# First graph layer: 14 of 830 gathered items are brought row by row by SyncE

## What was changed

Items 56, 112, ..., 784 (14 of them) are left out of GpSimd's list. SyncE reads their row numbers from a list in SBUF, eight at a time, into registers, and issues one DMA of 1 KB for each of the 128 rows, into two buffers of their own. A part of eight rows is due every third item, from 64 items ahead of the item's turn; the stores of merged rows lie between the parts. VectorE makes the list of row numbers (one more operation ahead of the loop) and sets the ones columns of the two buffers. TensorE waits for the item's rows on its own semaphore. The ring stays at 12 buffers, which GpSimd's 816 items share. The other hunks shift the semaphore counts by one.

```diff
+FETCHED = list(range(56, 800, 56))
+POOLED = [i for i in range(ITEMS) if i not in FETCHED]
+ROWS_A_LOAD = 8
+PARTS_A_CHUNK = P // ROWS_A_LOAD
+def fetch_time(at, part):
+    return max(0, at - 64 + 3 * part)
...
+    fetched = rec_space[:, 2 * EC + NGRP:2 * EC + NGRP + 2 * AW].rearrange("p (n a) -> p n a", a=AW)
+    fetch_list = wt[:, :].bitcast(I32)
...
+            if f:
+                v.tensor_scalar(fetch_list.rearrange("p (j e) -> p j e", e=P), runs[:, :, :, f], float(T * P - 1), None,
+                                ALU.min).then_inc(fields_out_v, 1)
...
         for i in range(ITEMS):
             m.wait_ge(hots_in, i // HOTS + 1)
-            m.wait_ge(ring_in[i % RING], 16 * (i // RING + 1))
+            if i in FETCHED:
+                k = FETCHED.index(i)
+                m.wait_ge(fetched_in[k % 2], EDGES + rows_fetched(k))
+                row = fetched[:, k % 2, :]
+            else:
+                k = POOLED.index(i)
+                m.wait_ge(ring_in[k % RING], 16 * (k // RING + 1))
+                row = ring[:, k % RING, 0:AW]
...
-        for i in range(ITEMS):
-            if i >= RING and i % 4 == 0:
-                g.wait_ge(sum_made, min(ITEMS, i + 4) - RING)
-            g.indirect_dma_start(ring[:, i % RING, 0:D], None, table,
+        for k, i in enumerate(POOLED):
+            if k >= RING and k % 4 == 0:
+                g.wait_ge(sum_made, POOLED[min(len(POOLED), k + 4) - RING - 1] + 1)
+            g.indirect_dma_start(ring[:, k % RING, 0:D], None, table,
...
+    def fetch_rows_sync(k, part):
+        i = FETCHED[k]
+        if k >= 2 and part == 0:
+            y.wait_ge(sum_made, FETCHED[k - 2] + 1)
+        lane = part * ROWS_A_LOAD
+        at = i // P * P + lane
+        rows = reg_values(ENG.SP, fetch_list[i % P:i % P + 1, at:at + ROWS_A_LOAD], T * P - 1)
+        for e in range(ROWS_A_LOAD):
+            y.dma_start(fetched[lane + e:lane + e + 1, k % 2, 0:D], tab[0][ds(rows[e], 1), :]).then_inc(fetched_in[k % 2], 16)
...
+    KEEP_LAG = MERGE_LAG + 3
+    def beside_first_sync(i):
+        for k, at in enumerate(FETCHED):
+            for part in range(PARTS_A_CHUNK):
+                if fetch_time(at, part) == i:
+                    fetch_rows_sync(k, part)
+        for n in group_ends_due(i - KEEP_LAG):
+            keep_rows_sync(n)
...
+        vs.then(v.memset(fetched[:, :, D:AW], 1.0))
...
-        keep_rows_sync()
+        y.wait_ge(table_written, TABLE)
+        y.wait_ge(fields_out_v, 3)
+        for i in range(ITEMS + KEEP_LAG):
+            beside_first_sync(i)
```

More of the change, by code:

```diff
@@ L368, in build @@
     same_set = sem("same_column_set")
-    dst_loaded, next_loaded, src_loaded, w_loaded = [sem(f"edge_{k}_loaded") for k in ("dst", "next", "src", "weight")]
+    dst_loaded, next_loaded, src_loaded, w_loaded = [sem(f"edge_{k}_loaded") for k in (
+        "dst_then_fetched_rows0", "next_then_fetched_rows1", "src", "weight")]
+    fetched_in = [dst_loaded, next_loaded]
     records_made, ready0, fall_known = sem("records_made"), sem("positions_begun"), sem("fall_known")
@@ L387, in ring_loads @@
             return NGRP if k == RING else len(range(k - RING - 1, NGRP, 3))
-        return ((len(range(k, ITEMS, RING)) + len(range(k % NG, SLOTS0, NG)) if l else 0)
+        return ((len(range(k, len(POOLED), RING)) + len(range(k % NG, SLOTS0, NG)) if l else 0)
                 + (len(range(k, CH, RING2)) if l == 2 else 0))
@@ L783, in take_items_vector @@
                     v.tensor_scalar(gidx[:, cols], read, float(T * P - 1), None, ALU.min).then_inc(fields_out_v, 1)
-        v.wait_ge(fields_out_v, 4)
+            if f:
+                v.tensor_scalar(fetch_list.rearrange("p (j e) -> p j e", e=P), runs[:, :, :, f], float(T * P - 1), None,
+                                ALU.min).then_inc(fields_out_v, 1)
+        v.wait_ge(fields_out_v, 5)
     def take_items_tensor(n):
@@ L811, in take_chunks_vector @@
             v.tensor_copy(gidx_c[:, cols], bank[6 + j // 4][:, 0:cols.stop - cols.start]).then_inc(fields_out_v, 1)
-        v.wait_ge(fields_out_v, 6)
+        v.wait_ge(fields_out_v, 7)
         v.tensor_scalar(gidx_c, gidx_c, 7, 1, ALU.arith_shift_right, ALU.logical_shift_left).then_inc(fields_out_v, 1)
@@ L817, in take_records_tensor @@
             m.wait_ge(runs_in, 32 * IJ)
-            m.wait_ge(fields_out_v, 6)
+            m.wait_ge(fields_out_v, 7)
         else:
             m.wait_ge(local_made, 3)
-            m.wait_ge(fields_out_v, 9)
+            m.wait_ge(fields_out_v, 10)
         for j in range(IJ):
@@ L837, in take_records_vector @@
             v.tensor_copy(gidx[:, cols], bank[6 + j // 4][:, 0:cols.stop - cols.start]).then_inc(fields_out_v, 1)
-        v.wait_ge(fields_out_v, 9)
+        v.wait_ge(fields_out_v, 10)
         vs.then(v.tensor_scalar(local_int, gidx[:, :], P - 1, None, ALU.bitwise_and))
@@ L841, in take_records_vector @@
         v.tensor_copy(dloc[:, :], local_int).then_inc(fields_out_v, 1)
-        v.wait_ge(fields_out_v, 11)
+        v.wait_ge(fields_out_v, 12)
     def one_hots(b):
@@ L908, in aggregate_tensor, with rows_fetched @@
             m.matmul(sum_bank(0, i)[:, 0:AW], lhsT=hot1[:, i % (2 * HOTS), :],
-                     rhs=ring[:, i % RING, 0:AW], start=True, stop=True).then_inc(sum_made, 1)
+                     rhs=row, start=True, stop=True).then_inc(sum_made, 1)
             beside(i)
     def aggregate_gpsimd(table):
-        g.wait_ge(fields_out_v, 2)
+        g.wait_ge(fields_out_v, 3)
         g.wait_ge(turned, 2)
         g.wait_ge(table_written, TABLE)
-        for i in range(ITEMS):
-            if i >= RING and i % 4 == 0:
-                g.wait_ge(sum_made, min(ITEMS, i + 4) - RING)
-            g.indirect_dma_start(ring[:, i % RING, 0:D], None, table,
-                                 IndirectOffsetOnAxis(ap=gidx[:, i:i + 1], axis=0)).then_inc(ring_in[i % RING], 16)
+        for k, i in enumerate(POOLED):
+            if k >= RING and k % 4 == 0:
+                g.wait_ge(sum_made, POOLED[min(len(POOLED), k + 4) - RING - 1] + 1)
+            g.indirect_dma_start(ring[:, k % RING, 0:D], None, table,
+                                 IndirectOffsetOnAxis(ap=gidx[:, i:i + 1], axis=0)).then_inc(ring_in[k % RING], 16)
+    def rows_fetched(k):
+        return 16 * P * (k // 2 + 1)
+    def fetch_rows_sync(k, part):
[7 more added lines that the diff above has]
+            y.dma_start(fetched[lane + e:lane + e + 1, k % 2, 0:D], tab[0][ds(rows[e], 1), :]).then_inc(fetched_in[k % 2], 16)
     def ring2_loaded(c):
@@ L957, in second_aggregate_gpsimd @@
     def second_aggregate_gpsimd(when):
-        g.wait_ge(fields_out_v, 10)
+        g.wait_ge(fields_out_v, 11)
         g.wait_ge(turned, 5)
@@ L1316, in beside_first_tensor, with keep_rows_sync @@
             sum_spread(b)
[L1319 to L1324, removed]
+    def keep_rows_sync(n):
+        y.wait_ge(rows_merged, n + 1)
+        if n:
+            y.wait_ge(rows_kept, 16 * n)
+        y.dma_start(kept_d[n], merged_rows[:, n % 2, :]).then_inc(rows_kept, 16)
+    KEEP_LAG = MERGE_LAG + 3
[6 more added lines that the diff above has]
+            keep_rows_sync(n)
     def late_row_in(n):
@@ L1947, in slot_loads @@
     def slot_loads(i):
-        return 16 * (len(range(i % NG, ITEMS, RING)) + i // NG + 1)
+        return 16 * (len(range(i % NG, len(POOLED), RING)) + i // NG + 1)
     def token_loads(i):
-        return 16 * (len(range(NG + i % NG, ITEMS, RING)) + i // NG + 1)
+        return 16 * (len(range(NG + i % NG, len(POOLED), RING)) + i // NG + 1)
     def gather_hidden(i):
```

## The computation

```python
def _L0_gnn_ref(features, src, dst, W_src, gamma, beta):
    feat_src = (features @ W_src).reshape(n, HEADS, HEAD_DIM)
    msgs = feat_src[src]
    sums = jax.ops.segment_sum(msgs, dst, num_segments=n)
    deg = jax.ops.segment_sum(ones(msgs.shape[0]), dst, num_segments=n)
    rst = sums / jnp.maximum(deg, 1.0)[:, None, None] + features...
    x = (x - mean) * jax.lax.rsqrt(var + BN_EPS) * gamma + beta    # batch norm of rst
    return jax.nn.relu(x)
...
x = x + _L0_gnn_ref(_layernorm(x, axis=-1), src, dst, ...)
x = x + _L0_ffn_ref(...)      # 8 experts, one chosen
x = x + _L1_gnn_ref(...)      # weighted graph layer by src, then an MLP
x = x + _L1_ffn_ref(...)      # 8 experts, two chosen
```

## Baseline

| what | value |
|---|---|
| time, median of three | 3717.97 us |
| the profiled execution: its own time, its span in the trace | 3721.28 us, 3719.5 us |
| mean granted TensorE clock | 0.871 of full speed |
| busy over the whole span: PE, DVE, POOL, ACT | 76%, 64%, 57%, 36% |
| 600 to 800 us (200 us): PE, DVE, POOL, ACT busy | 151.27, 156.35, 125.73, 119.36 us |
| the same stretch: mean busy share of the DMA engines, rate | 0.32, 91 GB/s |
| building of one-hot matrices, eight items, 128x1024, L851: mean of one | 1214 ns |

### Its profile

One profiled execution on the slowest core, in us unless ns is written; L12 is line 12 of the kernel. 1 busy time (PEld: TensorE's weight loads), 2 busy tenths in 40 slices (PEclk: granted clock), 3 DMA queues, 4 the chain that ended last, 5 costly groups with the idle time before them and its releaser, 6 DMA issues.

```text
span 3719.5 us, 51012 instructions
## 1 busy us (share of the span) xinstructions
PE 2837.8 (76%) x13585; PEld 2156.7 (58%) x13585; DVE 2379.9 (64%) x6208; ACT 1320.5 (36%) x3355; POOL 2135.5 (57%) x2137
## 2 busy tenths in 40 slices
PE   7667776877888778997798466666666666689999
PEld 5344444666666664555687344444444544479998
DVE  6676786787878777655566455656565555654443
ACT  6334555666666554441111001111111101134554
POOL 2666666666666644402554666666666666346666
PEclk9888888899889889998899677777887788799999
DMA  6333333333333335533454443433344343323443
GB/s 196 90 91 89 86 88 93 89 92 93 91 91 93 92 91 158 159 141 122 152 175 141 125 118 108 121 111 117 116 118 118 113 120 116 91 47 61 68 67 60
DMA packets 207902, 400.42 MB, mean 108 GB/s; under 512 B 47637, under 2 KB 131182, under 8 KB 207360
## 3 DMA queue, kind: packets, MB, share of 16 engines
q0 software_dynamic: 122656, 297.70, 30.4%
q1 hardware_dynamic: 83136, 97.49, 8.0%
q10 hardware_dynamic: 1824, 1.84, 0.2%
HBM read 311.61 MB, written 88.96 MB: 108 GB/s over the span
## 4 chain that ended last, share of the span: by engine, by line
PE 47%; DVE 18%; another core or an unknown queue 16%; issue 14%; ACT 2%; DVEq 2%; POOL 0%; DMA 0%; ACTq 0%; POOLq 0%
DVE acc_or_weights L870 7%; PE bank L908 6%; PE bank L2486 5%; PE bank L2495 5%; PE bank L951 5%; PE bank L2069 5%; PE bank L1769 5%; PE bank L1532 4%; PE bank L1222 2%; PE bank L2235 2%; PE bank L1305 2%; PE bank L2266 1%; PE bank L1409 1%; DVE normed L1183 1%
## 5 line engine op out<-in xcount | busy, mean ns | idle before, releaser
L870 DVE TENSOR_TENSOR acc_or_weights<-bank,acc_or_weights 128x257 f32 (+1 forms) x1660 | 700.5, 422 | 723.4 <-remote 465.5
L919 POOL DMA_INDIRECT ring_or_weights<-gather_table,item_other_node x830 | 797.6, 961 | 450.9 <-issue 215.9
L974 POOL DMA_INDIRECT ring_or_weights<-scaled_and_whole_rows,edge_records_by_src x782 | 745.1, 953 | 412.5 <-issue 216.3
L908 PE MATMUL bank<-ring_or_weights,normed 128*128 128x257 f32 x1660 | 564.9, 443 | 309.2 <-DVE acc_or_weights L870 181.3
L951 PE MATMUL bank<-ring_or_weights,normed 128*128 x1660 | 547.6, 467 | 245.9 <-issue 104.9
L951 PEld LDWEIGHTS bank<-ring_or_weights,normed 128*128 128x128 f32 x1660 | 350.2, 230 | 404.6 <-issue 359.4
L908 PEld LDWEIGHTS bank<-ring_or_weights,normed 128*128 128x128 f32 x1660 | 307.0, 213 | 462.3 <-issue 426.5
L858 DVE TENSOR_SCALAR normed<-iota_row,item_local_node,item_weight 128x128 f32<-128x128 f32 x830 | 286.5, 346 | 7.6 <-issue 7.6
L1286 ACT ACTIVATE acc_or_weights<-iota_row,ring_or_weights 128x128 f32<-128x128 f32 x782 | 284.9, 391 | 7.0
L2528 POOL DMA_INDIRECT out_rows<-normed x112 | 178.0, 1589 | 123.1 <-DVE normed L2403 90.1
L1222 PEld LDWEIGHTS bank<-normed 128*128 128x128 f32 x1564 | 232.3, 213 | 20.6 <-issue 3.3
(11 more groups left out here) (398 smaller groups left out, 4617.7 us busy)
## 6 DMA issues: line engine op xcount, KB each, us to landing
hidden_rows<-normed SPq DMA_DIRECT2D x49, 512.0 KB
ring_or_weights<-gather_table,item_other_node POOLq DMA_INDIRECT x830
ring_or_weights<-scaled_and_whole_rows,edge_records_by_src POOLq DMA_INDIRECT x782
acc_or_weights<-in_L_ffn_Wd SPq DMA_DIRECT2D x8, 1024.0 KB
acc_or_weights<-in_L_ffn_W SPq DMA_DIRECT2D x16, 512.0 KB
hidden_rows<-x_rows SPq DMA_DIRECT2D x7, 896.0 KB
gather_table<-normed SPq DMA_DIRECT2D x24, 258.0 KB
normed<-scaled_and_whole_rows SPq DMA_DIRECT2D x24, 256.0 KB
```

What stands on the lines that cost most here:

```text
L870: v.tensor_tensor(into, sum_bank(l, i)[:, 0:width], into, ALU.add).then_inc(added, 1)
L908: m.matmul(sum_bank(0, i)[:, 0:AW], lhsT=hot1[:, i % (2 * HOTS), :], rhs=ring[:, i % RING, 0:AW], start=True, stop=True).then_inc(sum_made, 1)
L919: g.indirect_dma_start(ring[:, i % RING, 0:D], None, table, IndirectOffsetOnAxis(ap=gidx[:, i:i + 1], axis=0)).then_inc(ring_in[i % RING], 16)
L974: g.indirect_dma_start(ring_flat[:, c % RING2 * D:(c % RING2 + 1) * D], None, tab[1], IndirectOffsetOnAxis(ap=gidx_c[:, c:c + 1], axis=0)) ...
```

## Forecast, written ahead of the run

It took no one engine to bound the first graph layer's loop: GpSimd in some stretches, VectorE with TensorE in others. 3718 us less 10 for gathers plus 1 for VectorE's operation gave 3709 us, range 3692 to 3755.

## Timing with the edit

New time over old: 1.0933, so slower.

The changed kernel took 4071.85 us (median of 10 runs, 4054.28 to 4082.4) beside 3719.51 us for the kernel before on the same chips: a ratio of 1.0933, with a 95% interval of 1.0904 to 1.0963. It is slower by some 350 us.

The account below looks back on a forecast made before the run.

Parts of the forecast that it names:

- 14 gathers fewer are worth about 10 us of their 17.6: First graph layer's loop: 14 gathers off GpSimd save at most 17.6 us, six tenths on the path, about 10 us.
- no one engine bounds the loop: First graph layer's loop: in some stretches GpSimd bounds it, in others VectorE with TensorE; 12 buffers even out little.
- 124.3 us of "remote" waits: GpSimd in the first graph layer's loop: counted within 231 us of waits for ring buffers, for TensorE's and VectorE's sums.
- bytes and DMA engines are no hindrance: Data movement: the bytes moved stay the same and the DMA engines are busy a third of the time.
- the sum: Whole kernel: 3718 us, less 10 for the gathers, plus 1 for VectorE's added operation, gives 3709 us.
- "should just keep up" with 0.66 us a row: SyncE in the loop: 128 rows in an item's 84 us; plain small DMAs took 0.24 to 0.47 us, register work extra.
- a lead of 64 items gives a margin: SyncE's rows in the loop: starting 64 items ahead of an item's turn gives a margin; no size given.
- The other side named ahead: SyncE needs 0.75 us a row, 96 us an item; TensorE held 12 us at each of 14; about 3860 us; slower 0.20.

## Afterwards

### Why the prediction was wrong

The main cause: SyncE, as the only issuer of 128 single rows an item, cannot keep up with a loop that needs an item's rows every 84 us. It took 0.86 us a row (1792 rows from 84.9 to 1626.4 us), 110 us an item, and TensorE stood up to 36 us at the items whose rows SyncE brings. Half of SyncE's time, 766 of 1541 us, went into stops, mostly of some 0.7 us each, which come about once in 3.3 of its instructions while GpSimd gathers; a row with an address from a register is three instructions, and a load of row numbers for every eight rows. With the same 1792 DMAs at fixed addresses, one instruction a row, the kernel took 3695.86 us, a ratio of 1.0006 to the kernel before; with register addresses 4071.85 us, a ratio of 1.0933.

Step by step:

- That 14 gathers fewer are worth about 10 us of their 17.6: it held. With the 14 items brought by nobody the kernel took 3679.82 us against 3692.94, 13 us less, 7 to 22 by the interval. Since that takes in 17.6 too, it does not show that no one engine bounds the loop, which the prediction concluded from the waits; it had read 124.3 us of "remote" waits as waits for ring buffers, though the profile does not name what ended them.
- That bytes and DMA engines are no hindrance: it held in the main. The row DMAs from fixed addresses and their waits cost some 16 us against none (3695.86 against 3679.82 us), a cost that the sum had left at nothing and that alone ate the gain.
- That SyncE "should just keep up" with 0.66 us a row: this is the step that failed. It priced a row by plain DMAs of 0.24 to 0.47 us (it calls them small; the one of 0.47 us loads edges into 112 partitions), issued ahead of the loop, where GpSimd issued no gathers. In such a stretch a row does stay within the 0.66 us that were to be had: 38 rows in 20 us, 0.53 us each, while GpSimd stood still. While GpSimd gathered it was 16 rows in 20 us, 1.25 us each, since SyncE was stopped for 0.7 us or 1.4 us at instructions of every kind. The kernel before did not show this: the 49 stores of SyncE in its loop, each alone, took 319 to 337 ns beside the same gathers.
- That a lead of 64 items gives a margin: it does not for a rate that is too low at every item. A lead is spent once. How much lead is needed showed with seven items, where SyncE has twice the time: 3728.86 us (ratio 1.0105), nearly all of the excess being one wait of 33.7 us at item 56, which comes too soon after the loop's start for its 128 rows; without that item 3703.04 us (ratio 1.0025).
- The other side named ahead, a row at 0.75 us and about 3860 us, had the mechanism right in the main and the price too low. The same sum with 0.86 us, (110 - 84) x 14 = 364 us less the 10 gained, comes near the 352 us measured. TensorE's own standing at the 14 items adds up to 265 us: 25 to 36.5 us at each of the first seven, at most 11.6 at the others, where part of SyncE's lateness came in by way of its late stores of merged rows, for which ScalarE waited 252 us. Given 0.20 as chance, it was taken for an outlier, and the range ended at 3755 us.

The two engines also settle against each other, which is why the mean is 0.86 and not 1.25. SyncE is slow while GpSimd gathers; TensorE then runs out of rows, the ring fills, GpSimd stops (524.2 us of waits in place of 106.6), and SyncE goes at 0.53 us a row until the item is complete. By the two rates: if about 80 us of gathering let 64 rows through, the other 64 need 34 us, together 114 us an item, an estimate that agrees with the 116 us measured over the first seven items. Over the other seven, 104 us each, the stores lay between the rows, and a part of the waiting was ScalarE's for them.

Two other explanations did not hold. Late stores of merged rows as a cause of their own: with them issued by ScalarE the kernel took 4057.0 us, a ratio of 1.0999, and TensorE stood 20 to 26 us at each of the last seven items, so that the waits for rows took the place of those for stores. Contention in proportion to the row DMAs: half of them cost a ninth of the loss (1.05% of 9.33%), and with all of them from fixed addresses the kernel was within 0.06% of the kernel before.

The Trainium skill ("DMA: Bandwidth & Descriptors", SWDGE vs HWDGE vs iDMA) says that descriptors of DMAs from SyncE and ScalarE are generated by hardware without GpSimd's rings and are therefore immune to VectorE locking GpSimd out. No run here tests that locking. But independence from GpSimd does not follow for the issuing engine as a whole: here SyncE's rows went from 0.53 to 1.25 us each while GpSimd gathered.

What stays open is what stops SyncE. Halving the bytes of the gathers left the stops (one in 3.5 instructions at 48 in place of 93 GB/s, the kernel at 4019.98 us), so it is not the volume of data. As far as they were counted they go by the number of instructions that SyncE runs one after the other: one in 3.3 was met with register addresses as with fixed ones, and of the 49 lone stores of the kernel before none took over 337 ns. Why that is so no run shows. Nor was a row tried with one of its extra instructions left out; together the load of eight row numbers and the two register instructions a row make the difference between 1.25 and 0.48 us.

### What to carry to other kernels

Before work is moved to an engine that is idle, price it by its rate against the rate that the loop asks for, with the other issuers running, and count every sequencer instruction of it, register moves too: a median of 225 ns a DMA says little if one instruction in three or four is stopped for 0.7 us. An engine that prefetches must need less time for an item than the loop leaves it; if it needs more, no lead repairs that. And price the gain with the replacement free (here 13 us of 3693) before paying 1792 DMAs for it.

### What the runs showed of the hardware

- SyncE is stopped for about 0.7 us at a time while GpSimd issues indirect DMAs, at register moves as well as at DMAs: 38 rows in 20 us without gathers, 16 with, and 14 with gathers of half the width. In rows issued one after the other about one instruction in 3.3 meets a stop (1064 on 3559; with one instruction a row 527 on 1772), and 6 on 2082 where GpSimd stands still. The 49 stores issued singly in the kernel before took 319 to 337 ns.
- A load of eight row numbers from SBUF into SyncE's registers took 782 ns in the median of 224; a row with a register address is three instructions (37, 29 and 225 ns in the median), and such rows follow each other every 0.41 us at best.
- TensorE's granted clock was 0.50, its lower level of 1.2 GHz, in the stretch from 190 to 210 us, in which TensorE stood waiting, and 0.91 in the one from 220 to 240. The matmuls with the rows that SyncE brought, which end such waits, took 635 ns in the median, those with gathered rows 382 ns:

```profile
L932 PE MATMUL bank<-ring_or_weights,normed x1632: 377/382/796, 88.2 to 1687.5; 128*128 128x257 f32 x182
...
L932 PE MATMUL bank<-edge_records_by_src,normed x28: 380/635/767, 210.3 to 1628.3; 128*128 128x257 f32 x28
```
